# Three edits at the end of the first part of a delta-rule attention: where the sigmoid stands, how many idle turns there are, who copies the last products

## The edit

On ScalarE the wait for the selected logits and the sigmoid move from behind the queries' root to a place right behind the 16th SiLU. Beta's copy (L1337) moves ahead of the copy of the last products, which is halved: ScalarE copies the first of the two banks, and VectorE the second, as the last instruction of its list in this block. On TensorE the counts of idle turns go from 16, 12 and 8 to 12, 10 and 4. The diff:

```diff
@@ tensor
                     select_beta()
                     inside_chunks(2)
-                    stay_warm(16)
+                    stay_warm(12)
                     turn(3, KEYS)
                     pe.wait_ge(beta_done, 1)
                     nc.tensor.transpose(ps[:, BETA_BANK, P:2 * P], beta[:].rearrange("p n h -> p (n h)"), ident[:]) \
                         .then_inc(beta_on_pe, 1)
-                    stay_warm(12)
+                    stay_warm(10)
                     inside_chunks(3)
                     turn(3, QUERIES)
-                    stay_warm(8)
+                    stay_warm(4)
@@ scalar
+                    act.wait_ge(beta_on_pe, 1)
+                    a(beta[:].rearrange("p (j m) h -> p m j h", m=GROUP),
+                      ps[:, BETA_BANK, 0:P].rearrange("p (m j h) -> p m j h", m=GROUP, j=TB), ACT.Sigmoid) \
+                        .then_inc(beta_done, 1)
                     roots(3, slice(HH, 2 * HH), GROUPS)
                     keep_gram(2)
                     keep_queries(2)
                     keep_keys(3)
                     spread_keys(act, scale, ACT_HEADS, 3).then_inc(spread_act, 1)
                     roots(3, slice(0, HH), GROUPS + 1)
-                    act.wait_ge(beta_on_pe, 1)
-                    a(beta[:].rearrange("p (j m) h -> p m j h", m=GROUP),
-                      ps[:, BETA_BANK, 0:P].rearrange("p (m j h) -> p m j h", m=GROUP, j=TB), ACT.Sigmoid) \
-                        .then_inc(beta_done, 1)
-                    keep_gram(3)
                     act.wait_ge(beta_on_pe, 2)
                     nc.scalar.copy(beta_t[:], ps[:, BETA_BANK, P:2 * P])
+                    act.wait_ge(gram_done, GROUPS)
+                    to, rows = gram_rows(n_t, GROUPS - 1, GRAM_BANKS[GROUPS - 1])
+                    nc.scalar.copy(to[:, 0], rows[:, 0])
                     keep_queries(3)
@@ vector
                     inverse_norms(last, queries, GROUPS + 1)
                     scale_rows(last, 0)
+                    dve.wait_ge(gram_done, GROUPS)
+                    to, rows = gram_rows(n_t, GROUPS - 1, GRAM_BANKS[GROUPS - 1])
+                    V.tensor_copy(to[:, 1], rows[:, 1])
```

## The program it belongs to

```python
q = _silu(_causal_shared_conv(x @ Wq, conv_q))
k = _silu(_causal_shared_conv(x @ Wk, conv_k))
v = _silu(_causal_shared_conv(x @ Wv, conv_v))
beta = jax.nn.sigmoid(x @ Wb)
qh = _l2norm(q.reshape(B, T, H, dk)).transpose(0, 2, 1, 3)
kh = _l2norm(k.reshape(B, T, H, dk)).transpose(0, 2, 1, 3)
...
A = jnp.einsum('bhncd,bhnmd->bhncm', k_beta, k)
M = jnp.where(stril, A, 0.0) + jnp.eye(chunk, dtype=q.dtype)
u = jax.scipy.linalg.solve_triangular(M, v_beta, lower=True)
w = jax.scipy.linalg.solve_triangular(M, k_beta, lower=True)
```

## Baseline

| | |
|---|---|
| timed runs | 464.28, 466.13, 468.23 us; median 466.13 |
| span of the profiled execution | 468.2 us (the 468.23 of the runs) |
| busy, share of the span | PE 74%, PEld 58%, DVE 69%, ACT 55%, POOL 22% |
| mean granted clock of TensorE | 0.874 of full speed |
| first part of the delta attention | up to 183.5 us, its last SiLU ends at 169.5 |

### One profiled run, no edit

The page is one execution under the profiler, slowest core; times in us unless marked ns, Lnnn a source line. Parts: engine busy times, 40 slices in busy tenths (PEclk is TensorE's granted clock), DMA queues, the critical chain, the costliest instruction groups (busy, mean ns, idle before and its releaser), DMA issues. The chain is left out here.

```text
span 468.2 us, 10194 instructions
## 1 busy us (share of the span) xinstructions
PE 345.0 (74%) x4018; PEld 270.8 (58%) x4018; DVE 322.6 (69%) x730; ACT 256.0 (55%) x527; POOL 101.4 (22%) x152
## 2 busy tenths in 40 slices
PE   1999778876599958252027788975999779888971
PEld 1544467765477747231026545654888677777861
DVE  5799997797416673999994368687895445542556
ACT  2879784466446782666223357657862336553241
POOL 6394000600000012200007400030077100003730
PEclk9999989897999997755559959997899789999986
DMA  7798000000000000000000000000012440222322
GB/s 217 243 353 294 0 0 1 0 2 0 0 3 1 3 3 1 0 1 1 0 0 3 4 3 6 3 1 1 1 45 102 132 162 1 91 104 88 99 60 90
DMA packets 18954, 24.84 MB, mean 53 GB/s; under 512 B 2582, under 2 KB 17068, under 8 KB 18860
## 3 DMA queue, kind: packets, MB, share of 16 engines
q1 hardware_dynamic: 17372, 19.99, 13.2%
q0 software_dynamic: 1536, 4.20, 2.8%
HBM read 18.02 MB, written 9.18 MB: 58 GB/s over the span
## 5 line engine op out<-in xcount | busy, mean ns | idle before, releaser
L1520 PE MATMUL ps<-ident,area 128*128 128x128 f32 x32 | 8.3, 409 | 40.6 <-DVE area L1850 40.6
L2198 PE MATMUL ps<-down_r,hidden_r 128*128 128x256 f32 x192 | 30.8, 320 | 6.7 <-DVE hidden_r L2498 3.8
L2198 PEld LDWEIGHTS ps<-down_r,hidden_r 128*128 128x128 f32 x192 | 29.4, 226 | 8.8 <-DVE hidden_r L2498 4.3
L2408 POOL DMA_INDIRECT stored<-results_dram,slots x16 | 16.7, 1045 | 67.4 <-DMA results_dram<-stored 62.8
L1520 PEld LDWEIGHTS ps<-ident,area 128*128 128x128 f32 x32 | 5.3, 202 | 43.4 <-DVE area L1850 43.4
L1847 DVE TENSOR_TENSOR third<-area 128x124 f32<-128x124 f32 (+15 forms) x31 | 29.3, 944 | 1.1
L1850 DVE TENSOR_TENSOR area<-area,third 128x124 f32<-128x124 f32 (+15 forms) x31 | 27.9, 901 | 1.1
L2230 PE MATMUL ps<-routed_up,xm_r 128*128 x138 | 23.4, 307 | 5.6 <-DVE stored L2510 2.7
L2182 PE MATMUL ps<-xm_r,gate_r 128*128 128x512 f32 x96 | 26.0, 407 | 1.0 <-ACT stored L2332 0.7
L1692 ACT ACTIVATE area<-ps,own_side 128x512 f32<-128x512 f32 (+1 forms) x16 | 15.9, 1100 | 19.1 <-PE ps L1520 19.1
L1748 ACT COPY area<-third 32x128 f32<-32x128 f32 x64 | 18.9, 295 | 13.1 <-DVE third L1894 11.9
(11 more groups left out here) (386 smaller groups left out, 987.4 us busy)
## 6 DMA issues: line engine op xcount, KB each, us to landing
stored<-in_L_ffn_sw_dram SPq DMA_DIRECT2D x3, 1024.0 KB
stored<-in_L_ffn_w_dram SPq DMA_DIRECT2D x1, 2048.0 KB
results_dram<-stored SPq DMA_DIRECT2D x2, 1024.0 KB, 4.5
stored<-rows_dram SPq DMA_DIRECT2D x1, 1920.0 KB, 8.0
x<-L_attn_hidden_state_dram SPq DMA_DIRECT2D x4, 256.0 KB, 3.6
out_dram<-x SPq DMA_DIRECT2D x4, 256.0 KB, 2.2
rows_dram<-L_attn_hidden_state_dram SPq DMA_DIRECT2D x1, 896.0 KB
stored<-rows_dram SPq DMA_DIRECT2D x1, 768.0 KB, 5.0
```

Source lines behind the costliest of these rows:

```text
L1520: last = nc.tensor.transpose(ps[:, bank, i * P:(i + 1) * P], inv[:, r].rearrange("p q c -> p (q c)"), ident[:])
L2198: last = nc.tensor.matmul(ps[:, t // 2, t % 2 * D:(t % 2 + 1) * D], hidden_r[:, n % 2, hp, t * P:(t + 1) * P], down_r[:, wp, a, :], start= ...
L2408: nc.gpsimd.indirect_dma_start(found[:, k, t, :], None, core.results_dram, bass.IndirectOffsetOnAxis(slots[:, k, t:t + 1], 0)) \
```

## Measured

Run time went down by 0.61%.

The changed kernel's median is 464.87 us (20 runs, 460.02 to 468.90) against 466.12 for the kernel before (20 runs, 463.15 to 473.01). The ratio is 0.9939, with a 95% interval of 0.9910 to 0.9969. It isn't the ratio of the medians, because runs far above the fastest of their kernel are left out of it. That is 2.8 us faster, between 1.4 and 4.2, and less than the 1% that the chances were given by. The forecast was 462.4 with a range of 460.2 to 465.2.

A forecast was written before the change was run, and what follows sets the result against it. Bound by the first part's end, which releases the transposes and VectorE's subtraction chain. 4.2 + 0.2 = 4.4 against the profiled execution (468.2 to 463.8); 3.7 taken from the median, 466.13 to 462.4, range 460.2 to 465.2.

The forecast's parts named there:

- What bounds the kernel: First part's end on ScalarE releases the 32 transposes and VectorE's subtraction chain; an earlier start ends the chain earlier, 4.2.
- The price of the move: Sigmoid behind the last SiLU puts two table loads ahead of the keys' root: root 1.37 late, keys 1.0 late.
- the 1.2 that the prediction named as a sign of being wrong: At the keys' copy on ScalarE: coming more than 1.2 late would show the prediction wrong.
- The rival of dearer loads: ScalarE stands still 1.3 longer around the added table load: 2.4 won from the median, 463.7; chance 0.06.
- The products: Last products on TensorE: 176.6 to 178.0 at full clock (1.41), ending 3.7 earlier than before.
- the stage: From the last SiLU's end to the start of the 32 transposes, which the prediction had starting 4.2 earlier.
- The half clock: TensorE's idle turns and products ran at half clock after the sigmoid wait: 1.34 + 0.55 = 1.89 on the path.
- The rival that the turns do not hold the clock: Clock 0.50 from the turns through the 32 transposes: 2.6 won, 3.4 lost, 469.0 for the profiled execution; chance 0.08.
- The table load later: The load at 289.50 goes, so VectorE's reciprocal no longer waits there: 0.2 at most.
- The size: Whole gain: 4.4 against the profiled execution, 2.5 without the clock's fall, 3.7 taken from the median.
- Given back: Clock may rise differently in the 24 idle turns at the chain's end: 1.6 lost, 464.0; chance 0.10.
- The wait above 1.82: VectorE waiting more than 1.82 behind its chain of subtractions would show the prediction wrong.

The follow-up runs named there:

- the second execution of before: The kernel before, unchanged, profiled once more: 468.61 us (1 run), last SiLU to 32 transposes 13.47.
- the early sigmoid: Changed kernel with beta's selection behind the 12th convolution and the sigmoid ahead of the third group's root: 461.34 us, ratio to before 0.9887.
- the kernel with 16 turns in the scan: Changed kernel plus 16 idle turns in the scan's first four steps: 461.96 us, ratio to before 0.9873.
- the bridged kernel: Kernel before with 28 more idle turns ahead of the wait for the sigmoid, which stays late: 463.86 us, ratio to before 0.9915.
- The rest alone: Changed kernel with the sigmoid back behind the queries' root, fewer idle turns and halved copy kept: 468.52 us, ratio to before 0.9987.
- the second executions of the two kernels: Kernel before and changed kernel, each unchanged and measured again: 468.61 us (1 run) and 463.76 us (7 runs).

## Afterwards

### Why the prediction was right, and where it was off

*What bounds the kernel.* Right: the second part started 4.4 earlier relative to the last SiLU, and the chain of subtractions followed it unchanged (63.46 and 63.43).

*The price of the move.* Root 1.37 late by the sum, 1.36 measured (2.90 instead of 1.54 behind the last SiLU); keys 1.0 by the sum, 1.1 measured (1.25 against the second execution of before, where their copy comes 3.90 behind the last SiLU, which is just past the 1.2 that the prediction named as a sign of being wrong); removed again by the early sigmoid, 1.2. The 1.30 per table load was right. The rival of dearer loads has fallen: the function follows each load within 1.29. The Trainium skill, ScalarE: Activation LUTs, section "What ACT_TABLE_LOAD costs", has the load's 1.28, which the trace shows, and 1.38 of drain, which it doesn't.

*The products.* The sum took 1.41 for them at full clock; they took 1.15. Why the row of before had 1.41 for a group at full clock is not known; the same group took 1.41 again in the kernel with 16 turns in the scan and 1.15 in the other later profiles at full clock. That, and a start 0.30 behind ScalarE's last copy instead of 0.41, are 0.37 less; the keys and small gaps took back about half, and the stage was 9.93 where the sum had 179.66 - 169.54 = 10.1.

*The half clock.* Priced at 1.89; the bridged kernel puts it at 2.45 against the first execution of before and 1.55 against the second. Against the first it was priced too low, in part because of the 1.41; with 1.15 at full clock the products lost 0.81 and not 0.55. It is real, it comes with the 3.23 of waiting, and its size depends on the execution: 14.37 and 13.47. That the clock may fall later than in the profiled execution, as the prediction said, is what the second one shows.

*The rival that the turns do not hold the clock.* It has fallen: with 10 turns fewer the clock stayed at 1.00, and without any it fell. What the rival described for its case, half clock at the start of the 32 transposes, is what happens when all the turns are gone.

*The table load later.* Without it VectorE's reciprocal doesn't wait; the step of the scan that it stands in takes 2.50 or 2.51 in the kernels where it runs at full clock, and 2.66 before, 2.67 in its second execution: 0.16, as said. The rest alone, which keeps the load, takes 2.56 there, so the load costs 0.05 to 0.16.

*The size.* The forecast took 3.7 from the median, and 2.8 (1.4 to 4.2) was measured by the ratio. With 3.5 to 4.4 in the stage and 0.16 in the scan, 3.7 fits the stage. The step that was weak is the one from the stage to the median. "Given back" was looked for at the 24 idle turns ahead of the scan, where it was 0.3 (4.58 instead of 4.28, and a wait of 2.13 instead of 1.82), and luck there was priced at 1.6. The wait above 1.82 is one of the prediction's signs of being wrong. It does not speak against the change, since the second execution of before has 5.29 and 2.84 there. The larger scatter lies in the scan, whose steps differ by 0.6 with the clock; there the profiled execution lost 2.55, while the second executions of the two kernels took 35.12 and 35.23. So the 2.5 by which the median missed the forecast is not shown to be a loss that the change makes; it is of the size by which executions of either kernel differ. That 464.87 lies within 460.2 to 465.2 is in part luck, since the range was widened by 1.6 for the 24 turns and the scatter came from the scan. It is luck too that the profiled span came out at 463.4 where the sum had 463.8: the last part of that execution of before was some 5 us longer than in any other.

*The scale.* The profiled execution was taken for the slowest of the three runs; by the 2 us between time and span it was slower than all of them. That the median execution loses less half clock than the profiled one, an argument of the prediction, was drawn from there; the second execution (13.47) fits it, but the reason given for it was wrong.

### What to carry to other kernels

When TensorE waits for one late input, count the wait itself and the half clock that may follow for the work behind it (here a wait of 3.23 and another 1.6 to 2.4). Moving the producer (4.00) or filling the wait with turns (1.6 to 2.4) was worth more here than shortening the work behind it (0.44 in all). A function that needs a table of its own goes where its engine waits anyway, and not in front of a chain that others wait for: the early sigmoid won 1.2 in the stage for 0.26 at the third group's root. Where runs of one kernel scatter with the mean granted clock, find the part of the program in which the clock stays low, before reading a gain of under 1% from medians.

### What the runs showed of the hardware

Within one kernel the time goes with the mean granted clock: over the changed kernel's 20 runs from 460.02 at 0.885 to 468.90 at 0.855, with a correlation of -0.96. In the scan the clock fell to 0.50 in every profiled execution without turns there and stayed there for 10 to 24 us. TensorE ran matmuls of 32 rows or columns then and shows 23.39 of 24.00 us as busy in the row of the changed kernel. With 16 idle turns of 128x128 in the first four steps the clock stayed at 1.00 for the whole scan.
